# Output stage of a graph layer's FFN: the slice weights transposed in place, thirteen of the 25 blocks earlier; bias added to the value rows

### Which function is being tuned?

```python
xn = layernorm(x)                                # x: 3125 x 256 float32
x = x + gnn(xn, edge_index, edge_type) + linear_attention(xn)
xn = layernorm(x)
fx = xn @ W_fx + b_fx                            # 512 columns: 8 heads of 64
w  = softmax(((xn @ W_x + b_x) per head @ W_slice + b_slice) / temp)   # 3125 x 8 x 64
tok = (fx^T w) / (sum_n w + 1e-5)                # per head, 64 tokens of 64
q, k, v = tok @ W_q, tok @ W_k, tok @ W_v
o = softmax(q k^T / 8) @ v                       # per head, 64 x 64
out = x + (w @ o, heads side by side) @ W_out + b_out
```

### What was edited?

TensorE transposes blocks 0 to 12 at places between the steps of the serial middle, and block b+13 ahead of the products of block b. ScalarE copies each turned block from the bank back over the block's own weights, once GpSimd has added those to the sum; the staging copies are gone. Some small products use other banks, as banks 0 and 1 now take turned blocks. An eighth of the output bias is added to every value row by VectorE (a softmax's eight heads sum to eight), which replaces ScalarE's two copies and the second addition of each block. Output rows have four buffers in place of two. The two products with zeros are left out: the first weighted product opens its bank. The output loops are unrolled.

```diff
-            for c in range(FC):
-                mm(pb[4 + c][:, :], ctxk[:, 0, 0:P], iota_row[:, :], start=True, stop=False, skip_group_check=True)
...
 # ScalarE
+            def take_slices(b0, b1):
+                for b in range(b0, b1):
+                    act.wait_ge(S("swT_ps"), b + 1)
+                    act.wait_ge(S("sw_summed"), b + 2)
+                    s_.activation(sw[:, b, :], pb[b % 2][:, :], ACT.Copy).then_inc(S("swT_ready"), 1)
+            take_slices(0, 4)
             for k, to in enumerate((qs, ks, vs)):
                 act.wait_ge(S("qkv_ps"), k + 1)
-                s_.activation(to[0:DH, :], pb[k][0:DH, :], ACT.Copy).then_inc(S("qkv_ready"), 1)
+                s_.activation(to[0:DH, :], pb[QKV[k]][0:DH, :], ACT.Copy).then_inc(S("qkv_ready"), 1)
+            take_slices(4, 6)
             act.wait_ge(S("attn_below"), 1)
             s_.activation(att_g[0:G, :], att_g[0:G, :], ACT.Exp, scale=float(DH) ** -0.5).then_inc(S("attn_exp"), 1)
-            for k in range(2):
-                act.wait_ge(S("v2_ps"), k + 1)
-                s_.activation(v2[:, 2 * k:2 * k + 2, :].rearrange("p q f -> p (q f)"), pb[6 + k][:, :], ACT.Copy).then_inc(S("v2_ready"), 1)
...
+            take_slices(6, NB)
...
 # TensorE
+            def turn_slices(b0, b1):
+                for b in range(b0, b1):
+                    if b >= 2:
+                        pe.wait_ge(S("swT_ready"), b - 1)
+                    for q in range(PAIRS):
+                        ins = tr(pb[b % 2][:, q * P:(q + 1) * P], sw[:, b, q * P:(q + 1) * P], ident[:, :])
+                    ins.then_inc(S("swT_ps"), 1)
+
+            turn_slices(0, 1)
             pe.wait_ge(S("sw_summed"), NB + 1)
             mm(pb[6][:, :], ones[:, :], swsum, start=True, stop=True).then_inc(S("norm_ps"), 1)
+            turn_slices(1, 3)
             pe.wait_ge(S("norm_ready"), 1)
...
+            turn_slices(3, 4)      # before tok_ready and the q, k, v products
...
+            turn_slices(4, 5)      # before qkv_ready and the scores
...
+            turn_slices(5, 9)      # before attn_ready (attention softmax)
...
+            turn_slices(9, 10)     # before attnT_ready
...
+            turn_slices(10, 11)    # before os_ready
...
+            turn_slices(11, 13)
             pe.wait_ge(S("v2_ready"), 2)
+            for b in range(NB):
+                if b + 13 < NB:
+                    turn_slices(b + 13, b + 14)
+                pe.wait_ge(S("swT_ready"), b + 1)
+                if b >= 2:
+                    pe.wait_ge(S("y_ready"), b - 1)
                 for q in range(PAIRS):
-                    ins = mm(pb[2 + s][:, 0:F], swT[:, s, q * P:(q + 1) * P], v2[:, q, :], start=(q == 0), stop=(q == PAIRS - 1))
+                    ins = mm(pb[2 + b % 2][:, 0:F], sw[:, b, q * P:(q + 1) * P], v2[:, q, :], start=(q == 0), stop=(q == PAIRS - 1))
                 ins.then_inc(S("y_ps"), 1)
...
 # VectorE
+            for k in range(2):
+                dve.wait_ge(S("v2_ps"), k + 1)
+                tt(v2[:, 2 * k:2 * k + 2, :], pb[6 + k][:, :].rearrange("p (q f) -> p q f", f=F),
+                   bout_b[:, :].unsqueeze(1).to_broadcast([P, 2, F]), ALU.add).then_inc(S("v2_ready"), 1)
+
+            for b in range(NB):
+                dve.wait_ge(S("y_ps"), b + 1)
+                if b >= 4:
+                    dve.wait_ge(S(f"out_done{b % 4}"), 16 * (b // 4))
+                tt(y[:, b % 4, :], pb[2 + b % 2][:, 0:F], x_sb[:, b, :], ALU.add).then_inc(S("y_ready"), 1)
```

More of the change, by code:

```diff
@@ L263, in build @@
         osbd = logit[:, 1, :].rearrange("p (q k) -> p q k", q=PAIRS)
-        sws = arena2[:, a3[0] - 2 * INNER:a3[0]].rearrange("p (s k) -> p s k", s=2)
-        swT = logit
-        y = xn
+        y = spare[:, 0:4 * F].rearrange("p (s f) -> p s f", s=4)
         sums = (pb[1], pb[6], pb[7])
@@ L285, in build @@
         XG = 5
+        QKV = (2, 3, 6)
         PEEL = 6
@@ L297, in _ @@
             sp.sem_inc(S("row_free"), 2)
-            sp.sem_inc(S("y_free"), 2)
             sp.wait_ge(S("pads_set"), 1)
@@ L388, in _ @@
                 load_xq(qn)
[L391 to L399, removed]
+            for b in range(NB):
+                n = last_block(b)
+                sp.wait_ge(S("y_ready"), b + 1)
+                sp.dma_start(out[b * P:b * P + n, :], y[0:n, b % 4, :]).then_inc(S(f"out_done{b % 4}"), 16)
+            for k in range(4):
+                sp.wait_ge(S(f"out_done{k}"), 16 * len(range(k, NB, 4)))
         @block.gpsimd
@@ L758, in _ @@
             mm, tr = nc.tensor.matmul, nc.tensor.transpose
-            pe.sem_inc(S("y_ps"), 2)
             pe.sem_inc(S("msg_ps"), 3 * SG)
@@ L1013, in _ @@
                     project(b - 2)
-            pe.wait_ge(S("sw_summed"), 1)
-            for c in range(FC):
-                mm(pb[4 + c][:, :], ctxk[:, 0, 0:P], iota_row[:, :], start=True, stop=False, skip_group_check=True)
             def transposes(b, u):
@@ L1029, in logits, with weighted @@
                 ins.then_inc(S("logit_ps"), 1)
-            def weighted(b, u, last=False):
+            def weighted(b, u, first=False, last=False):
                 k = TAIL if last else P
@@ L1035, in weighted, with slice_turn @@
                     ins = mm(pb[4 + c][:, :], xn4[0:k, u % 4, c * P:(c + 1) * P], sw[0:k, ds(b, 1), :].rearrange("p b k -> p (b k)"),
-                             start=False, stop=last, skip_group_check=True)
+                             start=first, stop=last, skip_group_check=True)
                 ins.then_inc(S("swx_ps"), 1)
-            def slice_turn(b, u):
+            def slice_turn(b, u, first=False):
                 logits(b + 2, u + 2)
                 transposes(b + 3, u + 3)
-                weighted(b, u)
+                weighted(b, u, first)
             for b in range(2):
@@ L1045, in _ @@
             transposes(2, 2)
-            slice_turn(0, 0)
+            slice_turn(0, 0, first=True)
             with pe.Fori(0, (NB - 5) // 4) as i:
@@ L1067, in _ @@
             ins.then_inc(S("tok_ps"), 1)
+            turn_slices(3, 4)
             pe.wait_ge(S("tok_ready"), 1)
             for k in range(2):
-                mm(pb[k][0:DH, :], wqkv[:, k, :], tokT[:, :], start=True, stop=True).then_inc(S("qkv_ps"), 1)
+                mm(pb[QKV[k]][0:DH, :], wqkv[:, k, :], tokT[:, :], start=True, stop=True).then_inc(S("qkv_ps"), 1)
             for h in heads:
-                ins = mm(pb[2][0:G, h], tokT[:, h], wqkv[:, 2, :], start=True, stop=True)
+                ins = mm(pb[QKV[2]][0:G, h], tokT[:, h], wqkv[:, 2, :], start=True, stop=True)
             ins.then_inc(S("qkv_ps"), 1)
+            turn_slices(4, 5)
             pe.wait_ge(S("qkv_ready"), 2)
             for h in heads:
-                ins = mm(pb[3][0:G, h], qs[0:DH, h], ks[0:DH, h], start=True, stop=True)
+                ins = mm(pb[4][0:G, h], qs[0:DH, h], ks[0:DH, h], start=True, stop=True)
             ins.then_inc(S("attn_ps"), 1)
+            turn_slices(5, 9)
             pe.wait_ge(S("attn_ready"), 1)
             for h in heads:
-                ins = tr(pb[4][0:G, h], att_g[0:G, h], ident[0:G, 0:G])
+                ins = tr(pb[5][0:G, h], att_g[0:G, h], ident[0:G, 0:G])
             ins.then_inc(S("attnT_ps"), 1)
+            turn_slices(9, 10)
             pe.wait_ge(S("attnT_ready"), 1)
@@ L1084, in _ @@
             for n, h in enumerate(heads):
-                ins = mm(pb[5][:, h], vs[0:G, n // 2 * P:n // 2 * P + P], attnT[0:G, h], start=True, stop=True)
+                ins = mm(pb[2][:, h], vs[0:G, n // 2 * P:n // 2 * P + P], attnT[0:G, h], start=True, stop=True)
             ins.then_inc(S("os_ps"), 1)
+            turn_slices(10, 11)
             pe.wait_ge(S("os_ready"), 1)
@@ L1091, in _ @@
                 ins.then_inc(S("v2_ps"), 1)
+            turn_slices(11, 13)
             pe.wait_ge(S("v2_ready"), 2)
-            def transposes(b, s):
-                pe.wait_ge(S("sws_ready"), b + 1)
-                for q in range(PAIRS):
[L1099 to L1107, removed]
-                    ins = mm(pb[2 + s][:, 0:F], swT[:, s, q * P:(q + 1) * P], v2[:, q, :], start=(q == 0), stop=(q == PAIRS - 1))
-                ins.then_inc(S("y_ps"), 1)
[L1110 to L1114, removed]
+            for b in range(NB):
[4 more added lines that the diff above has]
+                    pe.wait_ge(S("y_ready"), b - 1)
+                for q in range(PAIRS):
+                    ins = mm(pb[2 + b % 2][:, 0:F], sw[:, b, q * P:(q + 1) * P], v2[:, q, :], start=(q == 0), stop=(q == PAIRS - 1))
+                ins.then_inc(S("y_ps"), 1)
         @block.vector
@@ L1119, in _ @@
             own = Chain(dve, dve_own)
-            for name, free in (("ad_taken", 1), ("tab_taken1", 1), ("lin_added", 2), ("acc_added", 3), ("y_ready", 2)):
+            for name, free in (("ad_taken", 1), ("tab_taken1", 1), ("lin_added", 2), ("acc_added", 3)):
                 dve.sem_inc(S(name), free)
@@ L1182, in _ @@
```

(17 more changed lines are left out.)

### What does the profiler show before the change?

The page is one execution under the profiler, slowest core; times in us unless marked ns, Lnnn a source line. Parts: engine busy times, 40 slices in busy tenths (PEclk is TensorE's granted clock), DMA queues, the critical chain, the costliest instruction groups (busy, mean ns, idle before and its releaser), DMA issues.

```text
span 1193.8 us, 18227 instructions
## 1 busy us (share of the span) xinstructions
PE 982.4 (82%) x4788; PEld 741.2 (62%) x4789; DVE 722.8 (61%) x1659; ACT 574.1 (48%) x1358; POOL 478.1 (40%) x517
## 2 busy tenths in 40 slices
PE   3999999999747887877778777777769777998798
PEld 3877777777646765666556565656546552443586
DVE  2633222222126778778887787878877885777233
ACT  2145333333345656566656666666503225674153
POOL 3110000000777767677776777777504001333000
PEclk9699999999758889899998999999979999999599
DMA  7322222222544445454554545455331100000011
GB/s 246 120 87 122 122 122 122 122 122 122 190 138 150 135 129 178 131 171 147 162 157 125 177 143 177 141 165 155 89 97 45 31 1 0 0 0 0 1 53 55
DMA packets 53380, 132.75 MB, mean 111 GB/s; under 512 B 10595, under 2 KB 31713, under 8 KB 46818
## 3 DMA queue, kind: packets, MB, share of 16 engines
q0 software_dynamic: 20288, 57.31, 17.3%
q1 hardware_dynamic: 29342, 71.89, 16.0%
q10 hardware_dynamic: 3716, 3.15, 0.8%
HBM read 96.96 MB, written 35.35 MB: 111 GB/s over the span
## 4 chain that ended last, share of the span: by engine, by line
PE 59%; DVE 22%; issue 6%; ACT 4%; DVEq 4%; POOL 3%; DMA 1%; SPq 1%; ACTq 0%; POOLq 0%
PE bank L840 15%; PE bank L894 12%; PE bank L865 5%; DVE arena L1294 4%; PE bank L1108 4%; PE bank L879 4%; PE bank L829 3%; DVE work L1256 3%; DVE arena L1285 3%; POOL arena L465 2%; DVE work L1264 2%; DVEq L51 2%; PE bank L1035 2%; PE bank L1028 2%; ACT work L711 2%
## 5 line engine op out<-in xcount | busy, mean ns | idle before, releaser
L465 POOL DMA_INDIRECT arena<-table,idxT x416 | 397.1, 955 | 147.3 <-issue 117.5
L1294 DVE TENSOR_TENSOR arena<-arena,bank 128x264 f32 x416 | 177.9, 428 | 79.8 <-PE bank L894 66.9
L894 PE MATMUL bank<-arena,weights 128*128 128x264 f32 x544 | 162.7, 433 | 33.9 <-DVE arena L1294 20.7
L840 PE MATMUL bank<-arena,spare 128*128 128x264 f32 x800 | 188.3, 388 | 2.4 <-ACT arena L549 2.4
L840 PEld LDWEIGHTS bank<-arena,spare 128*128 128x128 f32 x800 | 147.8, 190 | 26.5 <-ACT arena L549 3.7
L894 PEld LDWEIGHTS bank<-arena,weights 128*128 128x128 f32 x544 | 101.8, 207 | 54.9 <-DVE arena L1294 25.0
L865 PE MATMUL bank<-adst,work 128*128 x832 | 113.1, 295 | 20.9 <-issue 20.8
L865 PEld LDWEIGHTS bank<-adst,work 128*128 128x128 f32 x832 | 108.8, 210 | 29.8 <-issue 28.8
L1285 DVE TENSOR_TENSOR arena<-arena,bank 128x1024 f32<-128x1024 f32 x104 | 124.9, 1202 | 1.7 <-ACT arena L650 1.1
L1203 DVE COPY arena<-bank 128x264 f32<-128x264 f32 x100 | 43.2, 432 | 129.3 <-PE bank L840 129.3
L454 POOL TENSOR_TENSOR x_sb<-x_sb,bproj_b 128x6400 f32<-128x6400 f32 x1 | 13.8, 13758 | 234.1 <-PE bank L822 234.1
(11 more groups left out here) (268 smaller groups left out, 1515.0 us busy)
## 6 DMA issues: line engine op xcount, KB each, us to landing
dst_bc<-dstl SPq DMA_DIRECT2D x26, 1024.0 KB, 5.5
table<-arena SPq DMA_DIRECT2D x25, 1056.0 KB, 3.9
arena<-table,idxT POOLq DMA_INDIRECT x416
xnT_kept<-spare SPq DMA_DIRECT2D x25, 128.0 KB, 1.7
arena<-xnT_kept SPq DMA_DIRECT2D x25, 128.0 KB, 2.6
x_sb<-in_x SPq DMA_DIRECT2D x1, 3072.0 KB
out<-spare SPq DMA_DIRECT2D x24, 128.0 KB
arena<-in_L_gnn_W ACTq DMA_DIRECT2D x1, 2048.0 KB
```

The lines of the kernel that those rows point to most:

```text
L465: g.indirect_dma_start(rows[:, g_ % 3, t, :], None, table_rows, bass.IndirectOffsetOnAxis(idxT[:, k:k + 1].bitcast(U32), 0)).then_inc(S(f" ...
L840: ins = mm(pb[2 + r % 2][:, 0:ROW], xnT[:, s, c, :], w_t[:, c, r, :], start=(c == 0), stop=(c == FC - 1))
L894: mm(sums[(u * SG + t) % 3][:, 0:ROW], oh[mo][:, t, :], rows[:, slot, t, :], start=True, stop=True).then_inc(S("msg_ps"), 1)
L1294: tt(at, at, sums[(u * SG + t) % 3][:, 0:ROW], ALU.add).wait_op(S("acc_added"), added_before, "sem-ge").then_inc(S("acc_added"), 1)
```

### How fast was the old version?

| What | us |
|---|---|
| median of 3 runs (lowest, highest) | 1191.16 (1189.07, 1202.5) |
| the profiled execution: its time, its span | 1196.19, 1193.8 |
| VectorE, last weights of the slice stage written | 1097.51 |
| serial middle, from the tokens' first product to the end of the value rows' | 1102.68 to 1131.68 |
| within it, TensorE without work (attention softmax) | 1117.57 to 1121.35 |
| output stage, first product to the last VectorE addition's end | 1134.43 to 1188.88 |
| one VectorE addition on 128 x 256 in the output stage, mean | 0.425 |

### What happened to the run time?

The edit hardly moved the run time (-0.48%).

The changed kernel took 1186.36 us in the median of 20 executions against 1190.61 us before, a quotient of 0.9964; the ratio of the fast executions of both is 0.9952, 95% interval 0.9933 to 0.9972, and the ratios below are of that kind. The profiled execution took 1194.47 us with a span of 1191.9 us.

The account below looks back on a forecast made before the run. TensorE was taken to bound the output stage; 5.3 + 1.6 + 0.4 - 0.9 = 6.4 us gave about 1185 us, and 6 to 7 us back from the clock gave 1178 us, 8 times in 10 between 1171 and 1187.

Parts of the forecast that it names:

- faster by over 1%: Outcome for the whole kernel's time, given a chance of 0.57, against 0.40 within 1% and 0.03 slower by over 1%.
- the way into the output stage: From the end of the value rows' product to the first output product: 2.75 us, to shorten by 1.6 us.
- The output stage sheds twelve turns: Output stage: at most twelve or thirteen turns go from TensorE, 12 x 0.44 = 5.3 us saved.
- one addition at its end: End of the output stage: the last block loses one addition, 0.4 us saved.
- the turn ahead of the norm product: Serial middle: block 0's turn lies on the path, one of two moved turns costing 0.9 us together.
- the two products with zeros would bring nothing: Slice stage: the zero products ran beside longer work, so leaving them out was counted as nothing.
- The step that failed: the clock: Serial middle: turns halve the idle time before the clock's fall and fill most of the softmax wait, returning 6 to 7 us.
- two turns on the path: Serial middle: blocks 0 and 4 cost 0.9 us together; the other moved turns fit into waits for VectorE.

### Why the prediction missed the size

The change made the kernel some 0.4% faster by the medians (1186.36 us against 1190.61 us; the ratio 0.9952 says 0.5%), and the forecast was 1178 us, 1.1% faster. The direction was right and the time lay within the range; the gain was a third of the forecast's 13 us, and "faster by over 1%" had the largest chance.

**Main cause of the outcome.** The output stage lost 5.99 us, 5.3 us of it because twelve turns no longer stand between its products, and the way from the last slice weights through the serial middle took back 2.41 us because turns that moved there stand partly on the path, most of them at half clock, 1.04 us each in place of 0.44 us. With 0.49 us saved on the way into the output stage the sum is -4.08 us. With all turns put back into the output stage the trace shows 89.5 us from the last slice weights to the last addition, against 87.3 us with the change and 91.4 us before: 2.2 us come from the moved turns, 1.8 us from the rest of the change, above all the dropped copies and additions. That split rests on one trace of each kernel; by the medians the kernel with the turns back took 1191.74 us, no less than the one before, so the times give the turns more.

**What held.** The output stage sheds twelve turns at 0.44 us (5.3 us) and one addition at its end (0.45 us), as forecast; the rest of the 5.99 us is the first output block, whose product took 1.99 us behind a wait before and 1.73 us right behind a turn after, both at a granted clock of 1.00. That the turn ahead of the norm product costs 0.4 us held (0.40). That the two products with zeros would bring nothing held in the number (109.38 and 109.24 us for the slice stage) but not in the reason, that they ran beside longer work, and so by luck. Without them the first transposes of the slice stage began 1.56 us after the start of VectorE's clearing, against 4.05 us before, where they waited for the zero products; the first products behind them then ran at half clock, 3.78 us against 1.98 us, and most of the lead was gone.

**The step that failed: the clock.** The forecast read the fall of the granted clock to 0.50 in the middle as the price of TensorE's idle 2.10 us ahead of the tokens, and expected 6 to 7 us back from filling idle time with turns. Nothing came back: the clock stood at 0.50 through 30.5 us in which TensorE was busy for 30.44 us. What the runs showed in its place is that the fall needs no idle time to speak of. In the kernel before, it came 2.1 us after the idle time had ended, in the tokens' narrow products (64 columns). With the thirteen turns done as ordinary products, TensorE was idle for 0.31 us ahead of the tokens, then busy with them for 5.07 of 5.10 us at full clock, and the clock fell 0.3 us behind them.

Turns that stood singly among narrow products did not bring the clock back. A longer series of full-width work in TensorE's wait for the attention softmax did, in four variants, 3.1 to 5.5 us after the series began: four turns done as products (5.3 us), more of the thirteen turns in one series (6.1 us), and, with all turns back in the output stage, 32 transposes (5.8 us) or eight products (5.6 us) whose results nobody reads. Series of 3.8 to 3.9 us there, of transposes in the changed kernel and of products in a variant, did not, though the value rows' product of 3.79 us did in the kernel before, where the clock rose 4.2 us after its start. So the runs do not tell length from place. In the changed kernel the clock rose 5.0 us after the start of the value rows' product, in the turns behind it. That product starts 32.8 us after the last slice weights, against 30.4 us before, as the turns had pushed it back, and the clock rose later too: 37.8 us in, against 34.5 us.

The Trainium skill, page "TensorE: Matmul & The Clock Gate", section "What's actually happening", says that the gate is set by how busy the engine has been recently. The trace agrees only if busy is not the busy time of the profile's rows, which was 15.00 of 15.00 us while the clock was at 0.50.

**The terms that were mis-sized.** The turns in the middle were costed at the full clock's 0.44 us, though the trace before showed a granted clock of 0.50 there. The forecast had two turns on the path, at 0.9 us together; all that the moved turns added there came to 2.4 us: 0.40 ahead of the norm product, 1.04 ahead of the scores, 0.23 and 0.29 where a turn outlasts VectorE's work beside it, 0.10 in the softmax wait, where a copy by ScalarE comes ahead of the exponential, and 0.32 in the tokens' products, which start later and so have more of their products behind the clock's fall. The way into the output stage was to shrink by 1.6 us and shrank by 0.49 us, as three turns at 1.53 and 0.63 us stand between the value rows and the first product, where VectorE's addition alone takes 0.69 us.

**Still open.** That the narrow products are what lowers the clock is argued and not shown, as no run changed them. What raises the clock for good in this middle was not found: after a series of transposes, or of products with the identity, it fell again 3.4 to 6.8 us later. It stayed up only with the thirteen turns done as products, where TensorE was busy without a gap (8.90 of 8.90 us) behind the series. In that kernel the last addition came 84.7 us in and the time was 1185.18 us, which the intervals do not separate from 1186.36 us.

### What carries over to other kernels?

Before work is moved into another engine's waits, cost it at the clock of the place where it lands: here a turn was 0.44 us in the stage it left and 1.04 us in the stage it joined. Filling idle time with scattered pieces among narrow products did not buy the clock back here; look at the granted clock and at what the instructions are, not at the busy share. A moved piece is free only where it is shorter, at that clock, than the wait that it stands in.

### What was not expected of the hardware?

- The granted clock stayed at 0.50 through 30.5 us in which TensorE was busy for 30.44 us. With the turns done as products it fell although TensorE had been busy for 5.07 of the last 5.10 us of narrow products.
- Transposes raised it as products did: 4.4 us into a series of 32 transposes, 3.9 us into a series of 16 product instructions.
- The two products with zeros may have had a use. They ran at 0.55 mean clock for 3.67 us at the start of the slice stage, and the next wide products ran at full clock, 1.98 us for four instructions. In all seven kernels without them, the changed one and six variants, the first such products ran at half clock and took 3.78 us. No run puts the zero products back alone, so the cause is not shown.

The start of the slice stage in the chain of waits of the kernel before (VectorE's clearing, zero products, first products) and then of the kernel after (clearing, transposes, first products):

```profile
988.13 0.50 DVE arena L1376
988.67 3.67 PE bank L1017 x4
...
993.04 1.98 PE bank L1028 x4
```

```profile
990.98 0.48 DVE arena L1355
992.54 0.70 PE bank L996 x2
...
993.71 3.78 PE bank L1002 x4
```
